# Two large loads asked for after the inputs of the first linear have landed

**Profile.** One profiled execution on the slowest core, in us unless ns is written; L12 is line 12 of the kernel. 1 busy time (PEld: TensorE's weight loads), 2 busy tenths in 40 slices (PEclk: granted clock), 3 DMA queues, 4 the chain that ended last, 5 costly groups with the idle time before them and its releaser, 6 DMA issues.

```text
span 2113.7 us, 43018 instructions
## 1 busy us (share of the span) xinstructions
PE 1889.0 (89%) x11181; PEld 1155.7 (55%) x11181; DVE 1383.4 (65%) x4732; ACT 609.6 (29%) x1405; POOL 1534.3 (73%) x1646
## 2 busy tenths in 40 slices
PE   6888899889889988998979999999999989999897
PEld 4444455555445445544545565566566656656565
DVE  6677777777777777777735555556556565556555
ACT  5133333333333333333322222222222222222222
POOL 2777777777777777777647777777777777777775
PEclk9999999999999999999978889879888898889888
DMA  6333333333333333333322222222222222222223
GB/s 183 92 92 95 98 93 94 97 96 93 95 98 93 94 95 98 91 95 93 84 78 70 72 70 70 70 66 71 72 70 70 71 71 70 71 70 68 70 71 84
DMA packets 141855, 179.46 MB, mean 85 GB/s; under 512 B 60517, under 2 KB 99941, under 8 KB 141450
## 3 DMA queue, kind: packets, MB, share of 16 engines
q0 software_dynamic: 77376, 132.16, 25.6%
q1 hardware_dynamic: 63162, 41.80, 7.1%
q10 hardware_dynamic: 1168, 3.64, 0.5%
HBM read 169.39 MB, written 7.95 MB: 84 GB/s over the span
## 4 chain that ended last, share of the span: by engine, by line
issue 22%; DMA 17%; POOL 17%; PE 16%; DVE 13%; SPq 1%; DVEq 1%; POOLq 1%; ACT 0%; ACTq 0%
POOL rows L562 17%; DMA rows<-h_rows,idx 16%; DVE prod L1011 7%; PE ps L702 3%; DVE prod L1007 3%; PE ps L708 3%; PE ps L717 2%; PE ps L672 1%; PE ps L698 1%; DMA edge_in<-in_edge 1%; PE ps L670 1%; PE ps L893 1%; PE ps L897 1%; DVEq L1020 1%; SPq L1281 0%
## 5 line engine op out<-in xcount | busy, mean ns | idle before, releaser
L562 POOL DMA_INDIRECT rows<-h_rows,idx x1612 | 1528.0, 948 | 564.0 <-issue 451.0
L576 ACT ACTIVATE hidden<-ps 128x128 f32<-128x128 f32 (+1 forms) x808 | 244.6, 329 | 1278.2 <-PE ps L673 507.0
L1007 DVE TENSOR_TENSOR prod<-ps,rows 128x256 f32<-128x256 f32 x806 | 339.2, 421 | 379.2 <-PE ps L702 125.5
L1011 DVE TENSOR_TENSOR prod<-ps,rows 128x288 f32<-128x288 f32 (+1 forms) x1612 | 574.3, 398 | 0.0
L717 PE MATMUL ps<-sel,part 128*128 128x96 f32 (+2 forms) x2828 | 403.8, 274 | 53.9 <-DVE acc L1024 44.9
L702 PE MATMUL ps<-weights,hidden 128*128 128x192 f32 x1612 | 426.2, 394 | 25.9 <-DVE prod L1011 22.4
L717 PEld LDWEIGHTS ps<-sel,part 128*128 128x128 f32 (+2 forms) x2828 | 354.6, 183 | 157.6 <-ACT part L583 89.9
L702 PEld LDWEIGHTS ps<-weights,hidden 128*128 128x128 f32 x1612 | 293.3, 216 | 168.9 <-ACT hidden L576 86.1
L708 PE MATMUL ps<-prod,whot 128*32 128x416 f32 (+1 forms) x3232 | 369.6, 533 | 0.3 <-issue 0.2
L1024 DVE TENSOR_TENSOR acc<-acc,ps 128x256 f32 (+1 forms) x404 | 155.7, 385 | 240.2 <-issue 212.0
L698 PE MATMUL ps<-weights,hidden 64*128 64x224 f32 x1612 | 268.9, 410 | 18.4 <-DVE prod L1011 13.0
(11 more groups left out here) (162 smaller groups left out, 1025.0 us busy)
## 6 DMA issues: line engine op xcount, KB each, us to landing
edge_in<-in_edge SPq DMA_DIRECT2D x101, 256.0 KB
rows<-h_rows,idx POOLq DMA_INDIRECT x1612
edge_in<-in_edge SPq DMA_DIRECT2D x202, 20.0 KB
h_rows<-h_out SPq DMA_DIRECT2D x46, 80.0 KB, 1.6
idx<-in_src SPq DMA_DIRECT2D x202, 4.0 KB
h_rows<-base SPq DMA_DIRECT2D x5, 400.0 KB, 5.0
attr<-in_attr ACTq DMA_DIRECT2D x1, 1616.0 KB, 15.8
out<-acc SPq DMA_DIRECT2D x4, 400.0 KB, 3.9
```

The source lines that it names most:

```text
L562: pool.indirect_dma_start(out=rows[:, q, h], out_offset=None, in_=h_dram[l][0:n_nodes], in_offset=bass.IndirectOffsetOnAxis(ap=idx[:, par, ...
L576: act.activation(hidden[:, q * wide:(q + 1) * wide], hid_ps[:, q * wide:(q + 1) * wide], ACT.Silu, scale=scale).then_inc(e.hidden, 1)
L1007: dve.tensor_tensor(prod[:, q, :, 0:2 * S].rearrange("p h (k c) -> p h k c", k=2), w[:, :, 0:2 * S].rearrange("p h (k c) -> p h k c", k=2) ...
L1011: ins_ = dve.tensor_tensor(prod[:, q, h, 2 * S:layer.pn].rearrange("p (k i c) -> p k i c", k=layer.k, i=3), spread(w[:, h, 2 * S:layer.wn] ...
```

**Starting point.**

| | before |
|---|---|
| time, median of 3 runs (lowest to highest) | 2109.53 us (2107.34 to 2118.55) |
| the profiled execution: its own time, its span | 2115.47 us, 2113.7 us |
| TensorE busy | 1889.0 us (89%) |
| GpSimd busy | 1534.3 us (73%) |
| VectorE busy | 1383.4 us (65%) |
| ScalarE busy | 609.6 us (29%) |
| mean bandwidth of the DMA engines, whole span | 85 GB/s |
| of the first 36.7 us: bandwidth, busy share of the DMA engines | 225 GB/s, 0.78 |

**Computes.**

```python
h_s = s @ lin1_ws * a * _inv(S_IN)                 # the first linear, nodes
h_v = jnp.einsum('nci,cd->ndi', v, lin1_wv) * a[:, :, None] * _inv(V_IN)
hid = jax.nn.silu(edge_scalars @ fc_w1 * _inv(R))  # edges
w = hid @ fc_w2 * _inv(FC_HID)
es = h_s[edge_src]                                 # gather of node rows
ev = h_v[edge_src]
...                                                # products of w, es, ev and edge_attr
agg_s = jax.ops.segment_sum(mid_s, edge_dst, num_segments=n) * inv_nn
agg_v = jax.ops.segment_sum(mid_v, edge_dst, num_segments=n) * inv_nn
```

**Modification.** ScalarE asks for the large weights and the edge attributes after the eighth piece of clearing instead of after the sixth, and before that it waits until both loads of the fifth step's `xa` have landed (`n0_in[n_steps - 1]`, 16 for each load; `n_steps` is 5, `NB` is 5, `n_rows` is 25). Nothing else differs.

```diff
             for t in range(n_rows):
                 act.activation(tile_of(t, L0), zero[:].to_broadcast([P, U0 * P]), ACT.Copy).then_inc(acc_zeroed, 1)
-                if t == min(NB, n_rows - 1):
+                if t == min(NB + 2, n_rows - 1):
+                    act.wait_ge(n0_in[n_steps - 1], 32)
                     act.dma_start(weights[:, front:], ins["weights"][:, front:]).then_inc(weights_landed, 16)
                     act.dma_start(attr[:], ins["attr"]).then_inc(attr_landed, 16)
```

**Effect.** The kernel needs nearly the same time, 0.25% less.

| | before | changed |
|---|---|---|
| median of 20 runs each (lowest to highest) | 2114.4 us (2107.34 to 2120.59) | 2108.86 us (2103.47 to 2112.14) |
| ratio, 95% interval | | 0.9975 [0.9965, 0.9985] |
| the profiled execution: its own time, its span | 2115.47 us, 2113.7 us | 2103.47 us, 2101.7 us |
| TensorE, GpSimd busy | 1889.0, 1534.3 us | 1868.0, 1534.3 us |

The gain is 0.0025 x 2114.4 us = 5.3 us (3.2 to 7.4 by the ends of the interval). The 2109.53 us of the table of before was the median of only three of these runs.

A forecast was written before the change was run, and what follows sets the result against it. The prediction took GpSimd to bound the kernel beyond its opening. The first gather comes 7.2 us earlier, less about 1 us for contention with the stores, leaving 6 us: 2109.5 - 6 = 2103.5 us, range 2098 to 2110.

The forecast's parts named there:

- GpSimd's gathers bound the kernel: Layer 0, 60 to 1040 us: one gather every 1.25 us, so the end moves as much as the first gather.
- The inputs land by about 13 us and the steps run without gaps from 6.94 us: First linear in the opening: last step ends near 24.1 us instead of 31.4, first gather 7.2 us earlier, near 29.4 us.
- The postponed loads land early enough: Opening: weights and attributes land by about 25 us, needed from about 24 us (weights) and 35 us (attributes).
- About 1 us taken back for contention with the row stores: Before the first gather: postponed loads contend with the first linear's row stores, costing about 1 us and leaving 6 us.
- the 6 us forecast: Net gain claimed at the first gather and the kernel's end, after about 1 us off for contention.
- The strongest case against: Postponed loads meet five row stores; last store takes 14.7 us, first gather near 40 us, end about 2113 us.
- The likeliest case: Whole kernel: time within 0.5% of the kernel before, chance 0.83.

**Why the mechanism was right and the forecast time was off.**

The main cause of the outcome: with the weights and attributes asked for later, the inputs of the first linear, which makes the rows that GpSimd later gathers, no longer share the DMA engines with them, the last of its five steps starts at 20.66 us instead of 27.92, and the first gather starts 5.65 us earlier (31.01 instead of 36.66 us). From there on GpSimd sends a gather every 1.25 us with hardly a pause, so the end moves along: 5.3 us, ratio 0.9975 [0.9965, 0.9985]. The prediction had this mechanism and nearly this gain; what failed is the time that it took the gain from, 2109.5 us, where 20 runs gave 2114.4.

- *GpSimd's gathers bound the kernel, and the end moves with the first of them.* Right. With the steps left early and only the first gather put back, to 37.7 us, the kernel took 2113.7 us, ratio to the kernel before 0.9999 [0.9981, 1.0017]: the gain was gone. With the first gather at 51.8 us, 15.1 us later than before, it took 1.0056 [1.0037, 1.0074] of the time before, 11.9 us more (7.8 to 15.7).
- *The inputs land by about 13 us and the steps run without gaps from 6.94 us, the last one ending near 24.1 us.* Right within 1 us: ScalarE, which waited for the inputs, asked for the weights at 13.84 us; the steps began at 6.98 us and VectorE took up the last one at 24.27 us.
- *The postponed loads land early enough.* Right: the weights landed at about 20.5 us and were first used at 24.09 us, the attributes landed at about 25.4 us and the first product came at 37.8 us.
- *About 1 us taken back for contention with the row stores.* Right in kind, mis-sized: from the end of VectorE's scaling to the first gather it took 5.75 us instead of 4.1, so 1.6 us. With the attributes asked for only after the stores it was 4.14 us again, in one execution. The net at the first gather was therefore 5.65 us, against the 6 us forecast.
- *The strongest case against: the last store takes as long as the crowded inputs did, 14.7 us, and the kernel ends at 2113 us.* It didn't come: the stores landed in 6.8 us in the median, and the first gather came 5.75 us after the last step was scaled.
- *2109.5 - 6 = 2103.5 us, range 2098 to 2110, within 0.5% at 0.83.* The failed step is the base of the sum: 2109.53 us was the median of three runs that spread over 11 us, and 20 runs gave 2114.4 us, 4.9 us more. Of the 5.4 us by which the forecast came out low, these are the larger part; the rest is the gain, 5.5 us by the medians instead of 6. Counted from 2114.4 us, 2103.5 us would have been a gain of 10.9 us, twice the measured one. That 2108.86 us still lies in the range, near its end, is owed to the range's width. The likeliest case was also put as "within 0.5%", as though no difference might be seen; 0.25% is within that bound, and yet it is a gain clear of its interval.

What the prediction didn't ask is which of the two loads did the harm. Either did most of it: with only the weights postponed the first gather came at 35.23 us, with only the attributes postponed at 34.49 us, 1.4 and 2.2 us earlier than before, where both together gave 5.65. From 8 to 12 us the inputs' queue moved 0.19 MB with both loads early, 0.20 or 0.17 MB with one, and 1.01 MB with none. The loads stand one behind the other on ScalarE's queue, so one alone holds SyncE's queue back as much as both while it lasts; the second step began just after that load had landed (16.2 us against about 4.42 + 11.5 = 15.9 us with the attributes early; 15.5 against 4.50 + 10.7 = 15.2 us with the weights early). With both early the third step waited for its inputs too, 1.20 us. The Trainium skill, page "DMA: Bandwidth & Descriptors", section "Queues, rings and completion order", says that a DMA engine goes round the queues that have work and drains a whole packet of one before it turns to the next. The packets of these traces fit: from 8 to 18 us in the kernel before there were 248 on ScalarE's queue, 11.8 KB each, and 244 on the other, 2.1 KB each, which is what turns taken in equal number would give: 2.92 MB went to the one and 0.51 MB to the other. Whether the profile's packets are those of the page isn't shown, nor are single turns, and no run varies the packets' size.

The two profiled executions differ by 12.0 us, of which only 5.65 lie in the opening. Another 4.45 us lie in layer 1, which took 1007 to 1012 us in all the traces taken, whatever was edited: taken here for spread of single executions, which the medians do away with. With the first gather alone put back, the median was that of the kernel before, so a lasting gain in layer 1 has little room.

**What to carry to other kernels.**

A large load on a second queue takes bandwidth from the small loads that the first work waits for, and here one of two such loads did most of the harm of both: order transfers by when they are needed, and move all of the late ones behind the urgent ones. Where one engine issues at a fixed pace to the end, a microsecond gained ahead of its first issue was, within the intervals measured here, a microsecond at the end, so long as it really started earlier; read that from its first instruction, not from the work that feeds it. A difference of a quarter of a per cent needs a base of many runs.

**What the runs showed of the hardware that was not expected.**

With a 1.5 to 1.6 MB load on the other queue, the inputs' queue got 0.17 to 0.20 MB in the 4 us from 8 to 12 us, where it moved 1.01 MB alone; by the shares of the DMA engines' time it had 13 to 15% of them. A second load behind the first made this last longer and not worse. The number of packets was shared nearly evenly (244 and 248 from 8 to 18 us with both loads there), the bytes were not (0.51 and 2.92 MB).
